# Opening of a gated two-layer block kernel rebuilt: load layout and order, fused normalisation of blocks 0 and 1, place of the second embedding rows

**Profile.** The page is one execution under the profiler, slowest core; times in us unless marked ns, Lnnn a source line. Parts: engine busy times, 40 slices in busy tenths (PEclk is TensorE's granted clock), DMA queues, the critical chain, the costliest instruction groups (busy, mean ns, idle before and its releaser), DMA issues.

```text
span 218.3 us, 3691 instructions
## 1 busy us (share of the span) xinstructions
PE 209.3 (96%) x1325; PEld 183.9 (84%) x1325; DVE 173.8 (80%) x362; ACT 133.6 (61%) x233; POOL 114.6 (52%) x82
## 2 busy tenths in 40 slices
PE   7859999999999999999999999999999999999994
PEld 2437688799899989899989999899999999899993
DVE  3499995998979797899999798877888787554745
ACT  3357857485756749496497758494857667444600
POOL 1296663747264562947755553646474654424420
PEclk9999999999999999999999999999999999999999
DMA  5999680000000000000000000020202001020205
GB/s 178 277 374 354 196 275 22 0 3 2 0 0 3 0 2 2 0 0 0 3 0 0 0 3 0 2 101 0 96 0 96 0 17 80 0 96 0 96 3 192
DMA packets 7421, 13.48 MB, mean 62 GB/s; under 512 B 1136, under 2 KB 4592, under 8 KB 7408
## 3 DMA queue, kind: packets, MB, share of 16 engines
q1 hardware_dynamic: 7408, 13.31, 17.7%
HBM read 9.12 MB, written 4.19 MB: 61 GB/s over the span
## 4 chain that ended last, share of the span: by engine, by line
PE 83%; DVE 7%; DMA 3%; ACT 2%; POOL 2%; issue 1%; SPq 1%; DVEq 0%; POOLq 0%
PE ps_o L687 40%; PE ps_h L668 36%; PE ps_n L655 6%; DMA adab<-ada_b 3%; DVE g_lo L464 1%; DVE norm L452 1%; DVE n_lo L459 1%; ACT xhat L354 1%; POOL norm L271 1%; ACT n_hi L361 1%; DVE xhat L505 1%; POOL norm L275 1%; PE ps_n L687 1%; DVE stats L433 1%; DVE nmr L446 0%
## 5 line engine op out<-in xcount | busy, mean ns | idle before, releaser
L366 ACT ACTIVATE ps_h<-ps_h,b1s 128x512 f32<-128x512 f32 x64 | 42.0, 655 | 59.5 <-PE ps_h L668 59.3
L687 PE MATMUL ps_o<-w_hi,g_hi 128*128 128x256 f32 x252 | 72.3, 287 | 0.4 <-DVE g_lo L464 0.4
L687 PE MATMUL ps_o<-w_hi,g_lo 128*128 128x256 f32 x252 | 71.3, 283 | 0.0
L687 PE MATMUL ps_o<-w_lo,g_hi 128*128 128x256 f32 x252 | 71.3, 283 | 0.0
L250 POOL TENSOR_TENSOR gated<-gated,gateb 128x512 f32<-128x512 f32 x30 | 38.8, 1294 | 53.9 <-DVE gated L471 53.6
L464 DVE TENSOR_TENSOR g_lo<-ps_h,g_hi 128x512 fp32r<-128x512 f32 x64 | 43.8, 687 | 23.1 <-ACT g_hi L369 23.0
L668 PE MATMUL ps_h<-n_hi,w_hi 128*128 128x512 f32 x128 | 50.5, 394 | 0.6 <-ACT n_hi L361 0.6
L668 PE MATMUL ps_h<-n_hi,w_lo 128*128 128x512 f32 x128 | 50.7, 396 | 0.0
L687 PEld LDWEIGHTS ps_o<-w_hi,g_hi 128*128 128x128 f32 x252 | 48.1, 191 | 2.9 <-DVE g_lo L464 1.0
L687 PEld LDWEIGHTS ps_o<-w_lo,g_hi 128*128 128x128 f32 x252 | 48.2, 191 | 1.6
L687 PEld LDWEIGHTS ps_o<-w_hi,g_lo 128*128 128x128 f32 x252 | 48.1, 191 | 0.0
(11 more groups left out here) (57 smaller groups left out, 175.6 us busy)
## 6 DMA issues: line engine op xcount, KB each, us to landing
X<-x SPq DMA_DIRECT2D x7, 512.0 KB, 7.5
y<-X SPq DMA_DIRECT2D x7, 512.0 KB, 2.6
w<-ff_w SPq DMA_DIRECT2D x4, 256.0 KB, 6.3
adaw<-ada_w SPq DMA_DIRECT2D x3, 256.0 KB, 5.9
X<-x SPq DMA_DIRECT2D x2, 256.0 KB, 2.9
w<-ssm_w SPq DMA_DIRECT2D x2, 256.0 KB, 8.1
w<-bwd_w SPq DMA_DIRECT2D x2, 256.0 KB, 8.1
adaw<-ffada_w SPq DMA_DIRECT2D x1, 512.0 KB, 7.8
```

Source lines behind the costliest of these rows:

```text
L366: nc.scalar.activation(ps_h[:, c, :], ps_h[:, c, :], func, bias=b1s[:, f * HC + c:f * HC + c + 1]).then_inc(s_gelu, 1)
L687: ins = nc.tensor.matmul(dst, g[:, c, t * P:(t + 1) * P], w[:, c, :], start=(c == 0 and n == 0), stop=(c == HC - 1 and n == 2))
```

**Old kernel.**

| what | value |
|---|---|
| median of the timed runs | 219.95 us (219.72 to 220.08) |
| span of the profiled execution | 218.3 us |
| TensorE matmul busy | 209.3 us, 96% |
| VectorE busy | 173.8 us, 80% |
| ScalarE busy | 133.6 us, 61% |
| GpSimd busy | 114.6 us, 52% |
| mean DMA rate over the span | 62 GB/s |
| granted TensorE clock | full in all 40 slices |

**Task.**

```python
emb = jax.nn.silu(t) @ ada_w + ada_b
shift, scale, gate_msa = jnp.split(emb, 3, axis=1)
norm = jnp.where(m, _layernorm(x) * (1.0 + scale[:, None]) + shift[:, None], 0.0)
fwd = gelu(norm @ ssm_w1 + ssm_b1, approximate=False) @ ssm_w2 + ssm_b2
bwd = flip(gelu(flip(norm) @ bwd_w1 + bwd_b1, approximate=False) @ bwd_w2 + bwd_b2)
x = x + gate_msa[:, None] * jnp.where(m, fwd + bwd, 0.0)
ff_ada = jax.nn.silu(t) @ ffada_w + ffada_b
shift_mlp, scale_mlp, gate_mlp = jnp.split(ff_ada, 3, axis=1)
ff_norm = _layernorm(x) * (1.0 + scale_mlp[:, None]) + shift_mlp[:, None]
return x + gate_mlp[:, None] * (gelu(ff_norm @ ff_w1 + ff_b1, approximate=True) @ ff_w2 + ff_b2)
```

**Patch.**

- The host lays the weights out so that each partition's row of a half is one run of 2 KB (before: rows of 1 KB); condition and first biases become one array, loaded from ScalarE's queue. The first half of `w1` is loaded ahead of block 1's x; the mask moves to the end of the opening loads.
- `silu` is made on GpSimd instead of VectorE.
- Blocks 0 and 1: VectorE forms (x - mean) * scale for all four tiles, then times `rstd` plus shift for the first two; ScalarE multiplies the last two by `rstd`, GpSimd adds their shift. Before, block 0 was normalised by (x * rstd - mean * rstd), then scaled, then shifted; block 1 went the regular way, with half of its `xhat` on VectorE.
- The high parts of `w2` of phase 0 are made on VectorE instead of ScalarE, and both low parts on GpSimd come ahead of `rstd` of block 2.
- On VectorE the rows `scale1[1]` and `shift[1]`, and `nmr` of block 2, come after `n_lo` of block 1.
- 10 + 9 matmuls on zeros instead of 12 + 8 + 1.

```diff
-WARM = (12, 8, 1)
+WARM = (10, 9)
...
             def load_ada(f, lo, hi, w, loaded):
-                sp.dma_start(adaw[f][:, :, lo:hi],
-                             w[:, lo:hi].rearrange("(k p) n -> p k n", p=P)).then_inc(loaded, 16)
+                sp.dma_start(adaw[f][:, lo:hi].rearrange("p m k n -> p (m k n)"),
+                             w[:, lo * HALF:hi * HALF]).then_inc(loaded, 16)
+            def load_weights(w, src, h, loaded):
+                dst = weight_half(w, h)
+                sp.dma_start(dst, src[:, h * HALF:(h + 1) * HALF].rearrange("p (k n) -> p k n", n=D)
+                             ).then_inc(loaded[h], 16)
             for j in range(2):
                 half = slice(2 * j * D, (2 * j + 2) * D)
                 sp.dma_start(X[:, half], x[:, half]).then_inc(s_x0[j], 16)
-            sp.dma_start(ct[:], condT.rearrange("(k p) b -> p k b", p=P)).then_inc(s_cond, 16)
-            load_ada(0, D, 2 * D, ada_w, s_ada[0])
-            load_ada(0, 0, D, ada_w, s_ada0)
+            load_ada(0, 1, 2, ada_w, s_ada[0])
+            load_ada(0, 0, 1, ada_w, s_ada0)
             sp.dma_start(adab[:, 0, 0:2 * D], ada_b[:, 0:2 * D].broadcast_to([P, 2 * D])).then_inc(s_adab[0], 16)
+            load_weights(w1[0], ssm_bwd_w1, 0, s_w1l[0])
             load_x(1, 1)
-            for h, w in enumerate((ssm_w1, bwd_w1)):
-                sp.dma_start(weight_half(w1[0], h), w.rearrange("(k p) n -> p k n", p=P)).then_inc(s_w1l[0][h], 16)
-            for h, w in enumerate((ssm_w2, bwd_w2)):
-                sp.dma_start(weight_half(w2[0], h), w.rearrange("(k p) n -> p k n", p=P)).then_inc(s_w2l[0][h], 16)
-            sp.dma_start(b1s[:], b1).then_inc(s_bias, 16)
+            load_weights(w1[0], ssm_bwd_w1, 1, s_w1l[0])
+            for h in range(2):
+                load_weights(w2[0], ssm_bwd_w2, h, s_w2l[0])
             load_x(2, 0)
-            sp.dma_start(mask8[:], mask).then_inc(s_maskl, 16)
-            load_ada(1, 0, 2 * D, ffada_w, s_ada[1])
-            load_ada(0, 2 * D, 3 * D, ada_w, s_adag[0])
-            load_ada(1, 2 * D, 3 * D, ffada_w, s_adag[1])
+            load_ada(1, 0, 2, ffada_w, s_ada[1])
+            load_ada(0, 2, 3, ada_w, s_adag[0])
+            load_ada(1, 2, 3, ffada_w, s_adag[1])
             sp.dma_start(adab[:, 1, :], ffada_b.broadcast_to([P, 3 * D])).then_inc(s_adab[1], 16)
             sp.dma_start(adab[:, 0, 2 * D:], ada_b[:, 2 * D:].broadcast_to([P, D])).then_inc(s_adabg, 16)
             sp.dma_start(b2s[:], b2.broadcast_to([P, 3, D])).then_inc(s_b2, 16)
+            sp.dma_start(mask8[:], mask).then_inc(s_maskl, 16)
             sp.wait_ge(s_x[1], 16)
             load_x(3, 1)
...
+            def add_shift_tail(b):
+                part = norm[:, HEAD * D:NT * D].rearrange("p (t d) -> p t d", d=D)
+                pool.wait_ge(s_shift, 1)
+                pool.wait_ge(s_over, b + 1)
+                nc.gpsimd.tensor_tensor(part, part, shift[0][:].unsqueeze(1).broadcast_to([P, NT - HEAD, D]),
+                                        ALU.add).then_inc(s_norm, 1)
+            pool.wait_ge(s_tanh, 1)
+            nc.gpsimd.tensor_scalar(th[:], th[:], 1.0, 0.5, ALU.add, ALU.mult).then_inc(s_th1, 1)
+            pool.wait_ge(s_th1, 1)
+            nc.gpsimd.tensor_tensor(silu[:].rearrange("p k (b r) -> p (k b) r", r=P // B),
+                                    th[:].unsqueeze(2).broadcast_to([P, KD * B, P // B]),
+                                    ct.unsqueeze(2).broadcast_to([P, KD * B, P // B]),
+                                    ALU.mult).then_inc(s_silu, 1)
             pool.wait_ge(s_const, 1)
             reciprocal_std(0, 0)
-            part = norm[:, HEAD * D:NT * D].rearrange("p (t d) -> p t d", d=D)
-            pool.wait_ge(s_scale, 1)
-            pool.wait_ge(s_xtail0, 1)
-            nc.gpsimd.tensor_tensor(part, part, scale1[0][:].unsqueeze(1).broadcast_to([P, NT - HEAD, D]),
-                                    ALU.mult).then_inc(s_scaled0[1], 1)
-            pool.wait_ge(s_shift, 1)
-            pool.wait_ge(s_scaled0[1], 1)
-            nc.gpsimd.tensor_tensor(part, part, shift[0][:].unsqueeze(1).broadcast_to([P, NT - HEAD, D]),
-                                    ALU.add).then_inc(s_norm, 1)
-            split_lo(w1_lo[0], w1[0], w1_hi[0], 0, 1)
+            split_lo(w1_lo[0], w1[0], w1_hi[0], 0, s_whi, 1)
+            add_shift_tail(0)
+            split_lo(w1_lo[0], w1[0], w1_hi[0], 1, s_whi, 2)
             reciprocal_std(1, 1)
-            split_lo(w1_lo[0], w1[0], w1_hi[0], 1, 2)
-            split_lo(w2_lo[0], w2[0], w2_hi[0], 0, 3)
-            add_shift(1, 0)
+            add_shift_tail(1)
+            split_lo(w2_lo[0], w2[0], w2_hi[0], 0, s_whi, 3)
+            split_lo(w2_lo[0], w2[0], w2_hi[0], 1, s_whi, 4)
...
             reciprocal_std(2, 0)
-            split_lo(w2_lo[0], w2[0], w2_hi[0], 1, 4)
             add_shift(2, 0)
...
+            act.dma_start(cond[:], cond_b1).then_inc(s_cond, 16)
             act.wait_ge(s_cond, 16)
-            nc.scalar.activation(th[:], ct[:], ACT.Tanh, scale=0.5).then_inc(s_tanh, 1)
+            nc.scalar.activation(th[:], ct, ACT.Tanh, scale=0.5).then_inc(s_tanh, 1)
...
+            def split_first(dst, src, loaded, h):
+                act.wait_ge(loaded[h], 16)
+                nc.scalar.activation(weight_half(dst, h), weight_half(src, h), ACT.Copy).then_inc(s_whi, 1)
+            def over_std_tail(b):
+                act.wait_ge(s_cent, 2 * b + 1)
+                act.wait_ge(s_rstd, b + 1)
+                if b > 0:
+                    act.wait_ge(s_T, b)
+                for t in range(HEAD, NT):
+                    ins = nc.scalar.activation(norm[:, t * D:(t + 1) * D], xhat[:, t * D:(t + 1) * D], ACT.Copy,
+                                               scale=rstd[b][:, t:t + 1])
+                ins.then_inc(s_over, 1)
...
-            normalise(0, 0, 0, norm, (2, 3), s_xtail0)
-            split_hi(w1_hi[0], w1[0], s_w1l[0], 0)
-            split_hi(w1_hi[0], w1[0], s_w1l[0], 1)
+            split_first(w1_hi[0], w1[0], s_w1l[0], 0)
+            over_std_tail(0)
+            split_first(w1_hi[0], w1[0], s_w1l[0], 1)
             n_high(0, 0)
-            split_hi(w2_hi[0], w2[0], s_w2l[0], 0)
-            normalise(1, 1, 0, xhat, (2, 3), s_xhat)
-            act.wait_ge(s_bias, 16)
             gelu(0, 0, 0, 0)
             gelu(0, 0, 0, 1)
-            split_hi(w2_hi[0], w2[0], s_w2l[0], 1)
+            over_std_tail(1)
             gelu(0, 0, 0, 2)
             gelu(0, 0, 0, 3)
             n_high(1, 1)
-            act.wait_ge(s_scaled, 1)
-            normalise(2, 0, 0, xhat, range(NT), s_xhat)
+            act.wait_ge(s_head, 2)
+            normalise(2, 0, 0)
...
+            def centre_scale(b, tiles):
+                for t in tiles:
+                    ins = nc.vector.scalar_tensor_tensor(xhat[:, t * D:(t + 1) * D],
+                                                         X[:, b * BW + t * D:b * BW + (t + 1) * D],
+                                                         mv[b][:, t, 0:1], scale1[0][:], ALU.subtract, ALU.mult)
+                ins.then_inc(s_cent, 1)
+            def over_std_shift_head(b):
+                dve.wait_ge(s_rstd, b + 1)
+                dve.wait_ge(s_shift, 1)
+                dve.wait_ge(s_cent, 2 * b + 2)
+                if b > 0:
+                    dve.wait_ge(s_T, b)
+                for t in range(HEAD):
+                    ins = nc.vector.scalar_tensor_tensor(norm[:, t * D:(t + 1) * D], xhat[:, t * D:(t + 1) * D],
+                                                         rstd[b][:, t:t + 1], shift[0][:], ALU.mult, ALU.add)
+                ins.then_inc(s_head, 1)
+            def split_second(dst, src, loaded, h):
+                dve.wait_ge(loaded[h], 16)
+                dve.wait_ge(s_whi, 2 + h)
+                nc.vector.tensor_copy(weight_half(dst, h), weight_half(src, h)).then_inc(s_whi, 1)
...
-            dve.wait_ge(s_tanh, 1)
-            nc.vector.tensor_scalar(th[:], th[:], 1.0, 0.5, ALU.add, ALU.mult).then_inc(s_th1, 1)
-            dve.wait_ge(s_th1, 1)
-            nc.vector.tensor_tensor(silu[:].rearrange("p k (b r) -> p (k b) r", r=P // B),
-                                    th[:].rearrange("p k b -> p (k b)").unsqueeze(2).broadcast_to([P, KD * B, P // B]),
-                                    ct[:].rearrange("p k b -> p (k b)").unsqueeze(2).broadcast_to([P, KD * B, P // B]),
-                                    ALU.mult).then_inc(s_silu, 1)
-            neg_mean_rstd(0, 0)
-            normalise_head(0, norm)
-            scale_row(0)
-            part = norm[:, 0:HEAD * D].rearrange("p (t d) -> p t d", d=D)
+            dve.wait_ge(s_emb, 1)
+            dve.wait_ge(s_adab[0], 16)
+            nc.vector.scalar_tensor_tensor(scale1[0][:], embed_rows(0)[1], 1.0, adab[:, 0, D:2 * D],
+                                           ALU.add, ALU.add).then_inc(s_scale, 1)
             dve.wait_ge(s_scale, 1)
```

(150 more changed lines are left out.)

**Outcome.** The kernel now needs 1.2% more time.

The changed kernel takes 222.68 us (median of 5, 221.96 to 225.0) against 220.08 us (median of 5; 219.95 over the first three) for the kernel before: ratio 1.0124, 95% interval 1.0072 to 1.0176, slower by 1.2%. The profiled execution is the longest of the five (225.0 us, mean granted clock 0.975, span 223.2 us), the other four took 221.96 to 223.43 us with clocks of 0.982 to 0.985, so that sizes read from the trace are larger than in the mean, which the ratios give.

What follows compares the result with a forecast made beforehand. TensorE, practically never idle from 28 us until the last blocks, was taken as the bound. Starting 1.5 us earlier and waiting 1.5 us more near 40 us sum to about 0: 219.8 us, range 218.3 to 221.2.

Steps and rivals of the forecast that it cites:

- the 0.4 us given back: Block 0's opening: VectorE, ScalarE and GpSimd's tail takes 0.4 us of the load's 1.0; first product 0.6 us earlier.
- contention in the fused passes: VectorE's fused passes: a side case in which VectorE loses time to contention, giving 221 us; no chance of its own.
- The landing of the `ada_b` load: Opening loads: 2 KB rows and one issue fewer ahead were to land this load 1.0 us earlier than 9.90.
- The balance behind it: TensorE reaches block 1's steps 1.5 us earlier, against 1.5 us new waiting near 40 us: about 0.
- about 36.2 was forecast: `nmr` of block 3 on VectorE moves from 34.87 to about 36.2, behind the later block 2.
- The late place of block 2's preparation: `nmr` of block 2 after block 1's `n_lo`: VectorE's scaling of block 2 begins near 29.2, 1.4 us later.
- the 1.55 us that the prediction took over as GpSimd's length: Fused tail before the first product: GpSimd's operation counted at 1.55 us, the tail taken as no shorter than before.

**Why the prediction was wrong.**

The prediction was 219.8 us, no difference, with a range up to 221.2; the kernel took 222.68 us, 1.2% more. The main cause is that VectorE and GpSimd block each other in the rebuilt opening: VectorE's passes in front of the first transposes took 2.8 us longer than undisturbed, and this alone is 0.9% of the time.

- **What failed: the 0.4 us given back between the landing of the `ada_b` load and the first product.** The prediction let this chain grow by 0.4 us, so that the first product would start 0.6 us earlier, and put nothing into the sum for VectorE and GpSimd blocking each other; "contention in the fused passes" appeared only as a side case, at 221 us. In the trace after, the chain took 9.21 us (9.35 to 18.56) instead of 5.55 (9.90 to 15.45): 3.7 us longer, and the first product started 3.1 us later. The second pair of centring passes took 2.92 us and the head pair 1.67 us, against 0.88 us for the same form undisturbed: 2.8 us together, all of it while GpSimd made `w1`'s low parts and added the tail's shift. The rest is the transposes at the lower clock, 1.97 instead of 1.09 us. With GpSimd made to wait for the head passes, and adding the tail's shift ahead of `w1`'s low part, the passes took 0.87 and 0.88 us, the chain 6.42 us, and the ratio to the kernel before fell from 1.0124 (1.0072 to 1.0176) to 1.0035 (1.0013 to 1.0057); with more filling matmuls on zeros in both cases, from 1.0091 (1.0061 to 1.0121) to 0.9997 (0.9971 to 1.0022). Either way the stall costs 0.9%, about 2 us. With only the order of GpSimd's two operations exchanged, the centring passes were free and the head pair stalled instead (2.84 us); the ratio, 1.0042 (0.9999 to 1.0086), does not tell how much the order alone brings.
- This is the rule of the Trainium skill, "SBUF — State Buffer", section "SBUF: two separate sides": GpSimd and VectorE share a port pair under an exclusive lock, held for the whole instruction, where VectorE's operation has two SBUF inputs and GpSimd's reads SBUF; the one that starts first wins. The traces agree: a pass that starts 0.02 us behind `w_lo` takes 1516 ns instead of 478, and where the pass came first by 0.11 us, GpSimd's `w_lo` was the one lengthened (1.49 instead of 1.26 us), and the next pass waited (1490 ns). Statistics with a single input kept their 1.40 us.
- **What was missed: the clock.** The late head left TensorE idle for 5.3 us; the granted clock went from 1.00 to 0.50 and stayed there until about 24 us, so the transposes took 1.97 instead of 1.09 us and the first product 8.5 instead of 5.8 us. The prediction named no such step. In the profiled execution that is 3.5 us of TensorE's work, but it was the longest of five. With 22 more matmuls on zeros in the hole the clock stayed full in every execution, and the ratio went from 1.0124 to 1.0091; with GpSimd already kept away, 9 more took it from 1.0035 to 0.9997. So it costs 0.3 to 0.4%, 0.7 to 0.8 us; the intervals of the pairs overlap, so the size is a best value, while the restored lengths are plain in the trace. The kernel before is not always free of it either: in 20 executions its mean clock lay between 0.982 and 0.999. The clock's two levels are also what the Trainium skill, "TensorE: Matmul & The Clock Gate", section "What's actually happening", states.
- **The landing of the `ada_b` load, said to come 1.0 us earlier:** no figure of the kernel before gave this size. It was 0.55 us in the profile after and 0.67 to 1.67 us in those of five kernels edited from it, so it lies inside the spread and isn't the step that failed. In the kernel before with the rearranged loads alone, the scale row began 0.8 us earlier, and the time was 0.9986 of the kernel before (interval 0.9958 to 1.0013): no effect that can be told.
- **The balance behind it, an earlier TensorE against a later block 2, summing to zero:** with both disturbances taken away the kernel takes 220.02 us, 0.9997 of the kernel before. `nmr` of block 3 stands at 36.56 (about 36.2 was forecast) and TensorE resumes behind `g_lo` at 40.91 (41.06 before). The sizes were smaller than forecast: TensorE came 0.9 us earlier, not 1.5, and gave back 0.7. In that profile the load did land 1.0 us earlier, yet the first product started only 0.16 us earlier, so that 0.9 us were given back there instead of 0.4: the total matched the forecast by steps of other sizes.
- **The late place of block 2's preparation is not the loss.** Put back ahead of block 1's `n_lo`, with GpSimd's order to match, it lengthened the kernel by 1.3% (222.74 us): the wait for `g_lo` fell by 0.5 us, and a wait of 2.0 us for `n_lo` appeared, behind a wait of VectorE for `rstd` (1.13 us) and an `nmr` that itself stalled beside a `w_lo` of GpSimd (1.25 us). In the one other order that was tried, less waiting near 40 us was paid for with more waiting before it.

The trace of the kernel before had the warning (timeline; start us, us, engine, line, operation):

```profile
10.46 0.69 DVE L561 TENSOR_TENSOR norm<-norm,scale 128x512 f32<-128x512 f32 x1
10.51 1.77 POOL L271 TENSOR_TENSOR norm<-norm,scale 128x512 f32<-128x512 f32 x1 [3.78 <-DVE scale L493]
...
11.52 1.30 DVE L566 TENSOR_TENSOR norm<-norm,shift 128x512 f32<-128x512 f32 x1
...
16.55 1.06 DVE L446 SCALAR_TENSOR_TENSOR nmr<-mv,rstd 128x4 f32<-128x4 f32 x1
...
17.64 1.66 DVE L505 TENSOR_SCALAR xhat<-X,rstd,nmr 128x256 f32<-128x256 f32 x2
```

VectorE's shift pass took 1.30 us beside GpSimd's, while the scale pass of the same size, which had started first, took 0.69; GpSimd's operations took 1.77 and 1.55 us, against 1.27 for the same size undisturbed. So the 1.55 us that the prediction took over as GpSimd's length was a stalled one. VectorE's 128x256 normalisation of two tiles, a form with one input tensor and two numbers per partition, also took 1.66 us beside a `w_lo` of GpSimd and 0.74 us alone; no run shows which property of that form makes it stall.

The runs add up: from 1.0124 the filling leads to 1.0091 and GpSimd kept away to 0.9997, and nothing is left over. Not shown is which part of the change (the fused form, `silu` on GpSimd, the order of `w_lo`) could still bring a gain if all were freed of the stall. Making GpSimd wait is not free: the chain from the load to the first product was then still 0.9 us longer than in the kernel before (6.42 against 5.55 us), since the tail's shift waits as well.

**What to carry to other kernels.**

Before a pass of VectorE with two SBUF inputs is put on the path, list what GpSimd does in the same microseconds: each of its elementwise operations can add almost its whole length to the pass (1.0 us of 1.26 here), and exchanging two of them moved most of the stall to the next pass (2.0 of 2.8 us were left). Sum the critical chain with those lengths, not with the undisturbed ones. And when an opening's chain gets longer, look at the filling work before TensorE's first product: in the changed kernel a hole of 5.3 us was followed by half the clock until about 24 us. With GpSimd kept away the hole was 1.9 us, and the profile still shows half the clock from 16 to 18 us, while the kernel before kept its full clock in the profile with holes of 1.4 and 0.5 us.

**What the runs showed of the hardware beyond that.**

- The stall struck even an operation on 128x4 elements: `nmr` took 1.25 us instead of 0.16 us beside `w_lo`, and 1.06 us in the kernel before.
- `n_lo`, an operation of VectorE with one input from PSUM (TensorE's output memory) and one from SBUF, did not stall: two took 1.29 us beside `w_lo` (with GpSimd kept away) and 1.29 us with GpSimd idle (in the changed kernel).
- The landing of the same load varies between executions: the `ada_b` load took 5.64 to 6.76 us from issue in seven profiles with the new loads, and 6.75 us in the one of the kernel before. Whether rows of 2 KB in the loads ahead of it shorten it can't be told from that.
